# A graph and expert network kernel: x and residual kept side by side, attention's results stored at once, masks laid out by lanes

### What does this kernel compute?

```python
x = x + gcn(layernorm(x))          # h = x @ W.T; segment_sum(norm * h[src], dst); layer norm; relu
x = x + moe(layernorm(x))          # 8 experts, the best 2 of each token, weighted
# attention over the edges, 4 heads of 64
h = (x @ W).reshape(n, H, C)       # x here is layernorm(x)
e = leaky_relu(al_src[src] + al_dst[dst], 0.2)
ee = exp(e - segment_max(e, dst)[dst])
alpha = ee / (segment_sum(ee, dst)[dst] + 1e-16)
out = segment_sum(h[src] * alpha[:, :, None], dst).reshape(n, H * C) + bias_gat
y = layer_norm(out + x @ W_res + b_res)      # with gamma and beta
x = x + y
x = x + capacity_moe(layernorm(x))  # each token to its best expert, at most CAP tokens each, width 1024
```

### What was edited?

Three things change. The residual lies behind x in one tile of 512 values a row (`pair`), both are stored to one array `mid` by one transfer a block, and the attention phase loads them by one. The new x and its norm lie in one tile `after` of 512 values a row and go to `ends_x` by one transfer, so the norm is no longer written into the accumulator `acc`. And the start phase writes, behind the masks, a second copy of them in the order of the lanes, by four transfers from memory to memory (one a head), so that a slot loads its masks of 64 lanes by one transfer and not by four. The bytes that a slot or a block loads and stores stay as they are.

```diff
+                for h in range(H):
+                    sp.dma_start(g["lane_masks"][:, h, :, :].rearrange("w t c -> w (t c)"),
+                                 g["masks"][0:NW * W, :].rearrange("(w t) c -> w (t c)", t=W)).then_inc(lanes_out, 16)
             sp.wait_ge(flags_ready, 1)
             sp.dma_start(g["flags"][:, :], head_flags[:, :, :, :].rearrange("w n h t -> w (n h t)")).then_inc(masks_out, 16)
...
+            sp.wait_ge(lanes_out, 16 * H)
...
-        x_blk = [sb(f"x_blk{k}", [P, D]) for k in range(PER)]
+        pair = [sb(f"pair{k}", [P, 2 * D]) for k in range(PER)]
+        x_blk = [both[:, 0:D] for both in pair]
+        res = [both[:, D:2 * D] for both in pair]
...
-                sp.dma_start(g["x_mid"][bass.ds(at, P), :], x_blk[k][:, :]).then_inc(x_out[k % 2], 16)
-                sp.dma_start(g["residual"][bass.ds(at, P), :], res[k % 2][:, :]).then_inc(rows_out[k % 2], 16)
+                sp.dma_start(g["mid"][bass.ds(at, P), :], pair[k][:, :]).then_inc(x_out[k % 2], 16)
...
             def residual(n, k):
                 dve.wait_ge(products_ready, n + 1)
                 dve.wait_ge(xn2_ready, n + 1)
-                if has(n, 2):
-                    dve.wait_ge(rows_out[k % 2], (n - k % 2) * 16)
                 xb = x_blk[k][:, :]
                 ch.link(v.tensor_tensor(xb, xb, next_beta[:, :], ALU.add))
-                v.tensor_tensor(res[k % 2][:, :], y_ps[1][:, 0:D], res_bias[:, :], ALU.add).then_inc(res_ready, 1)
+                v.tensor_tensor(res[k][:, :], y_ps[1][:, 0:D], res_bias[:, :], ALU.add).then_inc(res_ready, 1)
...
             def load(w, k):
                 at_least(sp, max_ready, w - 1)
-                for h in range(H):
-                    sp.dma_start(mask[k][h * W:(h + 1) * W, :], g["masks"][bass.ds(w * W, W), :]).then_inc(flags_in[k], 16)
+                sp.dma_start(mask[k][:, :], g["lane_masks"].rearrange("w h t c -> (w h t) c")[bass.ds(w * WH, WH), :]).then_inc(flags_in[k], 16)
...
-                for into, arr in ((self_row, "table1"), (res, "residual"), (x_mid, "x_mid")):
+                for into, arr in ((self_row, "table1"), (mid, "mid")):
                     sp.dma_start(into[:, :], g[arr][bass.ds(at, P), :]).then_inc(fetched, 16)
...
-                sp.dma_start(g["ends_x"][bass.ds(at, P), 0:D], x_new[:, :]).then_inc(stored, 16)
-                sp.dma_start(g["ends_x"][bass.ds(at, P), D:2 * D], tile_at(g["acc"], k, RA)[:, 0:D]).then_inc(stored, 16)
+                sp.dma_start(g["ends_x"][bass.ds(at, P), :], after[:, :]).then_inc(stored, 16)
...
+             "lane_masks": nc.dram_tensor("lane_masks", [NW, H, W, MASK], BF16).ap(),
```

More of the change, by code:

```diff
@@ L280, in start_phase @@
         masks_out = sem("masks_out")
+        lanes_out = sem("lanes_out")
         span_in = sem("span_in")
@@ L754, in flow_phase @@
         row = [sb(f"row{k}", [P, RW]) for k in range(2)]
-        res = [sb(f"res{k}", [P, D]) for k in range(2)]
         left = sb("left", [P, NB, H])
@@ L880, in _ @@
                 sp.wait_ge(x_out[k], 16 * count)
-                sp.wait_ge(rows_out[k], 32 * count)
+                sp.wait_ge(rows_out[k], 16 * count)
         @block.vector
@@ L1117, in table_row @@
                 if has(n, 2):
-                    act.wait_ge(rows_out[k % 2], (n - k % 2) * 16)
+                    act.wait_ge(rows_out[k % 2], (n - k % 2) * 8)
                 heads = y_ps[0][:, 0:RW].rearrange("p (h n) -> p h n", n=HW_)
@@ L1329, in gat_steps_phase @@
         self_row = sb("self_row", [P, RW])
-        res = sb("res", [P, D])
-        x_mid = sb("x_mid", [P, D])
+        mid = sb("mid", [P, 2 * D])
+        x_mid, res = mid[:, 0:D], mid[:, D:2 * D]
         others = sb("others", [P, D])
@@ L1334, in gat_steps_phase @@
         node = sb("node", [P, D])
-        x_new = sb("x_new", [P, D])
+        after = sb("after", [P, 2 * D])
+        x_new, x_normed = after[:, 0:D], after[:, D:2 * D]
         stats = sb("stats", [P, 2, 6])
@@ L1477, in _ @@
                         fetch(k + 1)
-            sp.wait_ge(stored, 32 * NB)
+            sp.wait_ge(stored, 16 * NB)
         @block.vector
@@ L1485, in spread_dst @@
             def spread_dst(w, k, trip):
-                dve.wait_ge(flags_in[k], trip * (16 * (H + 2)))
+                dve.wait_ge(flags_in[k], trip * (16 * 3))
                 at_least(dve, dst_ready, w)
@@ L1622, in join @@
                 dve.wait_ge(normed[0], k + 1)
-                at_least(dve, stored, 32 * k)
+                at_least(dve, stored, 16 * k)
                 ch.link(v.tensor_tensor(node[:, :], node[:, :], gamma[:, :], ALU.mult))
@@ L1738, in share_out @@
                 act.wait_ge(share_scaled, k + 1)
-                act.wait_ge(fetched, 48 * (k + 1))
+                act.wait_ge(fetched, 32 * (k + 1))
                 acc = headed_one(tile_at(g["acc"], k, RA)[:, 0:RW])
@@ L1752, in norm @@
                 act.wait_ge(scale_ready[n], k + 1)
-                src, out = ((node[:, :], node[:, :]), (x_new[:, :], tile_at(g["acc"], k, RA)[:, 0:D]))[n]
+                src, out = ((node[:, :], node[:, :]), (x_new[:, :], x_normed[:, :]))[n]
                 s.activation(out, src, ACT.Identity, bias=offset[:, n:n + 1], scale=rstd[:, n:n + 1]).then_inc(normed[n], 1)
@@ L1869, in turn_tokens @@
                 for c in range(KC):
-                    ins = t.transpose(xt_ps[:, c, :], tile_at(g["acc"], k, RA)[:, c * P:(c + 1) * P], g["ident"][:, :])
+                    ins = t.transpose(xt_ps[:, c, :], x_normed[:, c * P:(c + 1) * P], g["ident"][:, :])
                 ins.then_inc(xn_turned, 1)
@@ L2277, in program @@
              "table1": nc.dram_tensor("table1", [NB * P, RW], F32).ap(),
-             "residual": nc.dram_tensor("residual", [NB * P, D], F32).ap(),
-             "x_mid": nc.dram_tensor("x_mid", [NB * P, D], F32).ap(),
+             "mid": nc.dram_tensor("mid", [NB * P, 2 * D], F32).ap(),
              "masks": nc.dram_tensor("masks", [SQ * P * T, MASK], BF16).ap(),
+             "lane_masks": nc.dram_tensor("lane_masks", [NW, H, W, MASK], BF16).ap(),
              "drow": nc.dram_tensor("drow", [SQ * P, GROUP], BF16).ap(),
```

### What did one profiled run look like?

One profiled execution on the slowest core, in us unless ns is written; L12 is line 12 of the kernel. 1 busy time (PEld: TensorE's weight loads), 2 busy tenths in 40 slices (PEclk: granted clock), 3 DMA queues, 4 the chain that ended last, 5 costly groups with the idle time before them and its releaser, 6 DMA issues. The chain is left out here.

```text
span 6330.0 us, 76772 instructions
## 1 busy us (share of the span) xinstructions
PE 3983.8 (63%) x19865; PEld 2988.3 (47%) x19865; DVE 3243.4 (51%) x9212; ACT 2404.7 (38%) x7596; POOL 3490.6 (55%) x3620
## 2 busy tenths in 40 slices
PE   5267776767777776774555555555555555555999
PEld 3145555555555555553334434333444343344666
DVE  5544444444444444443555555555555555556345
ACT  3322222322222222232455545454555554554221
POOL 3366666666666666654555555555655555552222
PEclk9578888888888888886666666666666666666999
DMA  3545545545445454542343433433443344444231
GB/s 106 177 139 140 141 139 141 142 137 143 139 139 141 138 140 139 141 117 82 110 114 108 117 111 112 114 111 110 116 117 114 112 115 116 116 112 129 77 95 41
DMA packets 338812, 767.24 MB, mean 121 GB/s; under 512 B 79990, under 2 KB 178392, under 8 KB 338238
## 3 DMA queue, kind: packets, MB, share of 16 engines
q0 software_dynamic: 202704, 594.02, 34.1%
q1 hardware_dynamic: 135662, 168.07, 8.2%
HBM read 712.95 MB, written 58.60 MB: 122 GB/s over the span
## 5 line engine op out<-in xcount | busy, mean ns | idle before, releaser
L1430 POOL DMA_INDIRECT gat_steps_rows<-table,edges x1712 | 1661.5, 971 | 1226.5 <-PE gat_steps_sum_ps L1862 570.2
L826 POOL DMA_INDIRECT flow_rows<-table,edges x1708 | 1630.1, 954 | 1052.3 <-issue 428.6
L1862 PE MATMUL gat_steps_sum_ps<-gat_steps_rows,gat_steps_onehot 128*128 128x264 f32 x3424 | 1147.9, 492 | 269.5 <-issue 200.4
L1173 PE MATMUL flow_sum_ps<-flow_rows,flow_onehot 128*128 128x256 bf16 x5124 | 846.5, 312 | 503.8 <-issue 273.4
L1862 PEld LDWEIGHTS gat_steps_sum_ps<-gat_steps_rows,gat_steps_onehot 128*128 128x128 f32 x3424 | 780.5, 240 | 487.3 <-issue 264.6
L899 DVE TENSOR_TENSOR acc<-flow_sum_ps,acc 128x256 f32 x854 | 360.9, 423 | 1122.6 <-PE flow_sum_ps L1173 585.0
L1173 PEld LDWEIGHTS flow_sum_ps<-flow_rows,flow_onehot 128*128 128x128 bf16 x5124 | 553.4, 112 | 716.3 <-issue 362.9
L1729 ACT ACTIVATE gat_steps_rows<-gat_steps_rows 128x64 f32<-128x64 f32 x3424 | 832.4, 341 | 16.6 <-issue 16.3
L1583 DVE TENSOR_TENSOR acc<-gat_steps_sum_ps,acc 128x264 f32 x856 | 370.3, 433 | 885.1 <-remote 551.5
L1808 PE MATMUL gat_steps_lanes_ps<-ident,gat_steps_score 128*64 128x128 f32 x214 | 73.6, 448 | 957.4 <-ACT gat_steps_score L1706 820.9
L1225 PE MATMUL flow_y_ps<-flow_w,flow_hid 128*128 128x256 f32 x1568 | 515.4, 461 | 172.3 <-issue 84.3
(11 more groups left out here) (381 smaller groups left out, 5706.1 us busy)
## 6 DMA issues: line engine op xcount, KB each, us to landing
gat_steps_drow<-drow SPq DMA_DIRECT2D x107, 512.0 KB
gat_steps_rows<-table,edges POOLq DMA_INDIRECT x1712
flow_rows<-table,edges POOLq DMA_INDIRECT x1708
expert_w<-in_L_ffn_w SPq DMA_DIRECT2D x16, 1024.0 KB
table<-start_parts SPq DMA_DIRECT2D x49, 192.0 KB, 1.8
gat_steps_mask<-masks SPq DMA_DIRECT2D x428, 12.1 KB
table<-flow_row SPq DMA_DIRECT2D x49, 130.0 KB
gat_steps_self_row<-table SPq DMA_DIRECT2D x49, 130.0 KB
```

The source lines that it names most:

```text
L826: nc.gpsimd.indirect_dma_start(out=rows[n % RING][:, t, :], out_offset=None, in_=g["table0"][:, :], in_offset=bass.IndirectOffsetOnAxis(ap ...
L1173: ins = t.matmul(sum_ps[i % 2][:, :], onehot[i // AHEAD % 2][:, i % AHEAD * T + u, :], rows[i % RING][:, u, part * D:(part + 1) * D], star ...
L1430: nc.gpsimd.indirect_dma_start(out=rows[w % RING][:, t, 0:RW], out_offset=None, in_=g["table1"][:, :], in_offset=bass.IndirectOffsetOnAxis ...
L1862: ins = t.matmul(sum_ps[(w * SPW + s) % BANKS][:, :], onehot[k][:, i, :], rows[r][:, i, :], start=(i == s * T), stop=(i == s * T + T - 1))
```

### What were the times without the change?

| | |
|---|---|
| time, median of 3 | 6299.66 us (6297.85 to 6341.64) |
| the profiled execution | 6331.87 us, its span 6330.0 us |
| busy share of the span | PE 63%, VectorE 51%, ScalarE 38%, GpSimd 55% |
| start, flow and attention phase, read from the timeline | to about 230 us, to about 2900 us, to about 5810 us |
| gathers of the attention phase, L1430, GpSimd | 1712, 971 ns each |
| sums of the attention phase, L1862, PE | 3424 matmuls, 492 ns each |
| loads of masks, L1439 | 428, 12.1 KB each |
| stores of x and of the residual, their loads, the two stores to `ends_x` | 49 of each, 128 KB each |
| SyncE waits for `seg_max` before it loads a slot's masks | 638.9 us in 44 waits |
| SyncE waits for the flow phase's rows before it stores them | 1696.5 us in 36 waits |
| DMA packets | 338,812, 767.24 MB, mean 121 GB/s |

### What happened to the run time?

The edit cost 3.5% of the run time.

The changed kernel takes 6533.74 us (median of 10 runs, 6513.05 to 6547.18), the one before 6313.55 us (10 runs, 6296.14 to 6341.64). The ratio is 1.0349, with an interval of 1.033 to 1.0369: 220 us slower, where no change that matters was forecast.

A forecast was written before the change was run, and what follows sets the result against it. Attention slots were bounded by ScalarE's wait for TensorE, the start phase by SyncE's table stores with VectorE setting the pace behind. The sum was 6300 + 8 - 6, so 6302 us, between 6255 and 6335.

The forecast's parts named there:

- the term for the copies: Start phase: four mask copies, 5.3 MB at 360 GB/s, take about 15 us by themselves, ahead of the 49 table stores.
- The upper bound: Start phase: the copies delay the table stores by at most 25 us, if memory to memory goes at half the rate.
- the 63 us that a loss of 1% needs: Start phase: slower by over 1% needs copies holding the stores for 63 us, which 5.3 MB don't; chance 0.05.
- six buffers give little slack: Start phase: the table stores have six buffers, 6.6 us of slack against the copies' delay.
- 8 us for the start phase: Start phase: the copies ahead of the table stores cost 8 us of delay, which isn't won back.
- The parts forecast as idle: Flow-phase pairs: nothing gained, as SyncE waits for rows; one issue and one store fewer at attention's end: under 1 us.
- three issues fewer a slot: Attention phase: they shorten a SyncE queue that waits anyway; 0 to 0.1 us per slot, some 5 us over 107 slots.
- strongest way to the other side: Attention phase: the 9 to 10 us wait is for a DMA fetch, 0.8 us less a slot, 6222 us; chance 0.10.
- some 18 us before VectorE reads them: Attention phase: SyncE issues a slot's four mask loads, 1.69 us, some 18 us before VectorE first reads that slot's operands.

### Why was the prediction wrong?

**The main cause.** The change writes a second copy of the masks by four transfers of 107 rows each, from memory to memory, and they ran on one of the 16 DMA engines: a DMA share of 0.06 and 27 GB/s for nearly 200 us. The 5.29 MB took 196 us at that rate, and the start phase became 196.8 us longer (78.0 to 274.8), out of 220 us that the kernel lost by the medians (6313.55 to 6533.74). With 112 rows in each copy, and nothing else changed but 5% more bytes, the copies ran at 323 GB/s with a share of 0.98, the start phase was 14 us longer in place of 197, and the kernel lost 0.66% in place of 3.49%. With the masks' part undone and the rest of the change kept, the ratio was 0.9994 (0.9971 to 1.0017).

**The rule behind it.** Cut in four ways in one kernel, a copy of 107 rows took 52.5 us, of 106 rows 27.6, of 105 rows 6.3 and of 112 rows 6.1, landing included. These times fit one, two, fifteen and sixteen engines, the largest divisors up to 16 of the numbers of rows, and the DMA share was 0.06, 0.12 and 0.92 while 107, 106 and 112 rows were copied. The Trainium skill, page DMA: Bandwidth & Descriptors, section Why a DMA increments its semaphore by 16 and not by 1, states this rule for the slowest, that is the outermost, dimension of both sides; the runs agree with it in all four sizes.

**The step that failed** was the term for the copies: "about 15 us by themselves", taken from a stretch in which the engines moved 360 GB/s, and at most 25 us of delay. The rate of one stretch was carried over to a transfer of another shape. The measured share and rate, one sixteenth and 27 GB/s, make 196 us of the copies, thirteen times the term, and the start phase grew by 196.8 us. The upper bound went wrong in the same way, as it doubled the time for the kind of memory and never asked how many engines the transfer would have. The transfers behind the 360 GB/s were loads of weights and gathers of 128 rows, not copies of 107. The forecast's sentence that 5.3 MB can't hold the stores for the 63 us that a loss of 1% needs fell with it: they held them for nearly 200.

**What carried the mechanism was right.** The forecast said that the copies go ahead of the 49 table stores in SyncE's queue, that those stores end the start phase, that six buffers give little slack, and that VectorE doesn't win the time back. So it was: ScalarE wrote six blocks and then stood 199.6 us for a buffer, VectorE 197.6 us for ScalarE, and from there on the blocks followed each other in 1.1 us as before. There was a second way of holding up that the forecast hadn't: SyncE couldn't issue either. Its second copy took 17.7 us to issue, and the third, the fourth and the small store of flags behind them 47.7 to 51.4 us each, where the flags took 0.22 us before. The first table store behind them took 33.1 us to issue, until 360.4 us, and ScalarE's wait ended at 366.8 us. The Trainium skill, page DMA: Bandwidth & Descriptors, section Queues, rings and completion order, says that each engine takes its descriptors, the pieces of the transfers, in the order of its ring (its queue); by that, a store that is spread over all engines still ends behind the copies on the one, and the wait of 199.6 us for the first store's landing agrees. As the issue of that store was itself held up, no run here tells the order in the ring from the late issue.

**The size of the delay with engines enough.** The forecast had 8 us for the start phase, the copies' 15 less 6.6 of slack. With 112 rows it was 14. The copies took some 17 us there (an estimate, 5.53 MB at the window's 323 GB/s), ScalarE's longest wait for a buffer grew from 3.1 to 17.5 us, and the slack of six blocks gave back little of it. So the term would have been too small even with all engines, but by 6 us.

**The parts forecast as idle brought nothing.** The forecast had the pairs in the flow phase and the merged stores bring nothing. With these kept and the masks' part undone, 21,170 fewer packets moved the time by at most 0.3% either way (ratio 0.9994, 0.9971 to 1.0017). It also had three issues fewer a slot bring next to nothing, as SyncE waits anyway, and in no run did they bring a gain. Its strongest way to the other side, a slot that gets 0.8 us shorter as the DMA engines are less crowded, didn't come: from ScalarE's fade of the first slot to that of the last of the 107 slots it was 2813.5 us before and 2822.1 after. One reading behind this was off, to the safe side. The forecast had the masks issued some 18 us before VectorE reads them. But the load issued at 4000.93 us follows the `seg_max` of the slot then running, and loads the slot after the next. So VectorE first reads the loaded operands not at 4019.40, where the next slot begins, but a slot later, at 4046.51, some 45 us after the issue. The two lines are of the kernel before.

```profile
4000.55 0.35 DVE L1528 SCALAR_TENSOR_TENSOR gat_steps_seg_max<-gat_steps_mask,gat_steps_lanes_ps,gat_steps_with_left 64x128 f32<-64x128 bf16 x1
...
4046.51 0.75 DVE L1489 TENSOR_SCALAR gat_steps_onehot_t<-gat_steps_drow,pidx 128x2048 bf16<-128x2048 bf16 x1 [0.44 <-issue]
```

**What stays open.** Some 25 us, 0.4%, are lost outside the start phase: 220 less 197 in the whole change by the medians, 42 less 14 with 112 rows by the ratio. With the copies of 112 rows made but the masks loaded as before, the kernel lost 0.27% (0.03 to 0.51), which its start phase explains. That points to the one load of 64 rows from the new layout, but the intervals of the two runs overlap, and they come from two chips. From the first fade to the last, three profiled executions with one load took 2818.9 to 2844.7 us, two with four loads 2809.6 and 2813.5. The three differ by as much among themselves, 26 us, as the amount in question, so the cause of this rest is not shown.

### What carries over to other kernels?

Before you price a transfer by bytes over a rate, look at the outermost dimension of both sides and take its largest divisor up to 16: a count that comes out of the problem, here 107 windows, can be prime and put megabytes on one engine. Padding to the next multiple of 16, or cutting off the rest (105 rows and 2), brings nearly the full rate: 105 and 2 rows took 8.8 us one after the other, where 107 at once took 52.5. And a rewrite that saves issues on a queue which waits anyway had here nothing to set against the one-time cost that it added to a phase where nothing else could run.

### What did the runs show of the hardware?

In copies from memory to memory, with the engines counted by the DMA share, one DMA engine moved 27 GB/s (share 0.06), two 53 GB/s (0.12), and sixteen 303 GB/s (0.92), or 323 GB/s in a window that the first stores of the table share (0.98): less than sixteen times the one. Transfers crowded onto one engine also blocked their issuer: with 1.3 MB copies waiting, SyncE needed 47.7 us to issue the 107 KB of the flags, where behind copies of 112 rows it needed 0.36. In the profile this appears as long issues on SyncE's queue and not as a wait, so the list of waits for SyncE doesn't name it.
